# Attention maxima split and turned once per unit of two head pairs; first expert tokens requested in the routing phase; result stored per batch

## What was changed

In the core, a unit's two pairs are now split, turned, copied and stored together (32 columns of maxima where there were 16, one turned block of 96 rows where there were two of 48). They are turned at slot 24 of the unit before, or, for the first unit, after the fills that are done ahead; these are 50 now and not 54. Four loads bring the maxima back, and the unit's first product waits for all four. The first five tiles of tokens are requested by SyncE at the end of the routing phase, into a buffer that lives over both phases. The separate store phase is gone: SyncE stores each batch when VectorE has added its rows.

```diff
-    LEAD, PAIR = 3, 2 * len(P1)
-    TURN_A, TURN_O, TURN_B, TURN_P = 3, 9, 21, 27
-    ROWS = 3
+    PAIR = 2 * len(P1)
+    LEAD, TURN_O, TURN_M, TURN_P = 50, 9, 24, 29
+    ROWS, MROWS = 3, 2 * 2 * TB
...
+        def fill_at(u, q):
+            return SLOTS * u + q + LEAD
...
-            def maxima(j):
-                k = j % 2
-                sp.wait_ge(s_p1r, number["maxima", j] + 1)
-                if j >= 2:
-                    sp.wait_ge(s_nml[k], 32 * (j // 2))
+            def maxima(u):
+                k = u % 2
+                sp.wait_ge(s_p1r, number["maxima", u] + 1)
+                if u >= 2:
+                    sp.wait_ge(s_nml[k], 64 * (u // 2))
                 sp.dma_start(net.nmd[k, :, :], nmT[:, k, :]).then_inc(s_nst, 16)
-                sp.wait_ge(s_nst, 16 * (j + 1))
-                src = net.nmd[k, :, :].rearrange("(l h i) t -> h l (i t)", l=LVL, h=2)
-                for par in range(2):
-                    r = 64 * par + QROWS
-                    sp.dma_start(QS[r:r + LVL, j % (HEADS // 2), :], src[par]).then_inc(s_nml[k], 16)
+                sp.wait_ge(s_nst, 16 * (u + 1))
+                src = net.nmd[k, :, :].rearrange("(l j h i) t -> j h l (i t)", l=LVL, j=2, h=2)
+                for j in range(2):
+                    for par in range(2):
+                        r = 64 * par + QROWS
+                        sp.dma_start(QS[r:r + LVL, (2 * u + j) % (HEADS // 2), :], src[j, par]).then_inc(s_nml[k], 16)
...
-                if f == 0 and hu % 2 == 0:
-                    pe.wait_ge(s_nml[hu // 2], 32 * (u + 1))
+                if f == 0 and hu == 0:
+                    pe.wait_ge(s_nml[u % 2], 64 * (u // 2 + 1))
...
-            for J in range(LEAD):
-                for m in range(PAIR):
-                    pass1(J, m)
-                    if J and m == 3:
-                        turn_maxima(J - 1)
+            for x in range(LEAD):
+                pass1(x)
+            turn_maxima(0)
             for u in range(NUNIT + 1):
                 for q in range(SLOTS):
-                    if q == TURN_A and 2 * u + 2 < NPAIR:
-                        turn_maxima(2 * u + 2)
+                    if q == TURN_M and u + 1 < NUNIT:
+                        turn_maxima(u + 1)
                     if q == TURN_O and u:
                         turn_unit(u - 1, 0)
-                    if q == TURN_B and 2 * u + 3 < NPAIR:
-                        turn_maxima(2 * u + 3)
...
-                if m == PAIR - 1:
-                    split_maxima(J)
+                if J % 2 and m == PAIR - 1:
+                    split_maxima(J // 2)
...
@@ attn_out, SyncE
             for k in range(2):
                 sp.wait_ge(net.s_ar[k], 16 * 2 * TB * (NB // 2))
+            for j in range(XSLOTS):
+                load_tokens(sp, net, j)
...
+def load_tokens(eng, net, j):
+    k = j % XSLOTS
+    r = eng.value_load(net.trow[0:1, j:j + 1], min_val=0, max_val=(NE * NB * S) - BANK)
+    src = net.arena[bass.ds(r, BANK), :].rearrange("(p q) c -> p q c", q=4)
+    eng.dma_start(net.xt[:, k, :, :], src).then_inc(net.s_tl[k], 16)
...
@@ moe, SyncE
-            for j in range(XSLOTS):
-                load_tokens(j)
...
+            if last:
+                for b in range(NB):
+                    sp.wait_ge(s_xd, b + 1)
+                    sp.dma_start(net.out[b].rearrange("(i p) d -> p i d", p=P), net.X[:, b * TB:(b + 1) * TB, :]).then_inc(s_out, 16)
+                sp.wait_ge(s_out, 16 * NB)
...
@@ moe, VectorE
-                for s in range(2):
-                    ch.link(dve.tensor_tensor(X, X, back[:, s, b, :, :], ALU.add))
+                ch.link(dve.tensor_tensor(X, X, back[:, 0, b, :, :], ALU.add))
+                dve.tensor_tensor(X, X, back[:, 1, b, :, :], ALU.add).then_inc(s_xd, 1)
...
-        phase(store)
```

More of the change, by code:

```diff
@@ L358, in attn_core @@
         masked, cmask = sb("masked", [P, ROWS, BANK]), sb("cmask", [P, BANK])
-        nm, nr = sb("nm", [P, 2 * TB]), sb("nr", [P, 2 * TB])
-        nb = sb("nb", [P, 2, LVL, 2 * TB], BF16)
-        nmT = sb("nmT", [LVL * 2 * TB, 2, P], BF16)
+        nm, nr = sb("nm", [P, MROWS]), sb("nr", [P, MROWS])
+        nb = sb("nb", [P, 2, LVL, MROWS], BF16)
+        nmT = sb("nmT", [LVL * MROWS, 2, P], BF16)
         oT = sb("oT", [P, S])
@@ L374, in pass1_turn @@
             return 1 - m % 2, m // 2
+        NFILL = PAIR * NPAIR
+        def fill_at(u, q):
+            return SLOTS * u + q + LEAD
         def rounds():
             number = {}
-            for J in range(LEAD):
-                for m in range(PAIR):
-                    number["fill", J, m] = len(number)
-                    if J and m == 3:
-                        number["maxima", J - 1] = len(number)
+            for x in range(LEAD):
+                number["fill", x] = len(number)
+            number["maxima", 0] = len(number)
             for u in range(NUNIT + 1):
                 for q in range(SLOTS):
-                    J = 2 * u + LEAD + q // PAIR
-                    if q in (TURN_A, TURN_B) and 2 * u + 2 + (q == TURN_B) < NPAIR:
-                        number["maxima", 2 * u + 2 + (q == TURN_B)] = len(number)
+                    if q == TURN_M and u + 1 < NUNIT:
+                        number["maxima", u + 1] = len(number)
                     if q in (TURN_O, TURN_P) and u:
                         number["unit", u - 1, int(q == TURN_P)] = len(number)
-                    if u < NUNIT and J < NPAIR:
-                        number["fill", J, q % PAIR] = len(number)
+                    if fill_at(u, q) < NFILL:
+                        number["fill", fill_at(u, q)] = len(number)
             return number
@@ L398, in turned_maxima @@
         def turned_maxima(n):
-            return ps1[n % ROWS][0:LVL * 2 * TB, 0:P // 2].bitcast(BF16)
+            return ps1[n % ROWS][0:LVL * MROWS, 0:P // 2].bitcast(BF16)
         def diagonals(*fills):
@@ L476, in _ @@
                 sp.wait_ge(s_zero, 1)
-            last = [2 * ((NW * e + NW - 1) // 2) + 3 for e in range(NE)]
-            for j in range(NPAIR):
-                maxima(j)
+            last = [(NW * e + NW - 1) // 2 + 1 for e in range(NE)]
+            for u in range(NUNIT):
+                maxima(u)
                 if prepare:
[L481 to L484, removed]
+                    for c in range(4):
+                        clear_rows(4 * u + c)
+                    if u in last:
+                        e = last.index(u)
                         store_parts(e)
@@ L487, in _ @@
                             load_raw(e + 2)
[L488 to L491, removed]
+                if u and u + GROUPS - 1 < NUNIT:
+                    sp.wait_ge(s_pvf, NF * u)
+                    load_unit(sp, net, u + GROUPS - 1)
             if prepare:
@@ L498, in _, with pass1 @@
         def _(pe):
-            def pass1(J, m):
+            def pass1(x):
+                J, m = divmod(x, PAIR)
                 h2, f = pass1_turn(m)
@@ L503, in pass1 @@
                 r, g = 64 * h2, 2 * k // HPG
-                n = number["fill", J, m]
+                n = number["fill", x]
                 if k % 2 == 0 and m == 0:
@@ L557, in values, with turn_maxima @@
                     ins.then_inc(s_pvf, 1)
-            def turn_maxima(J):
-                n = number["maxima", J]
-                pe.wait_ge(s_nb, J + 1)
+            def turn_maxima(u):
+                n = number["maxima", u]
+                pe.wait_ge(s_nb, u + 1)
                 pe.wait_ge(s_p1r, n - ROWS + 1)
-                pe.transpose(turned_maxima(n), nb[:, J % 2, :, :].rearrange("p l c -> p (l c)"), net.identb[:, :]).then_inc(s_p1f, 1)
+                pe.transpose(turned_maxima(n), nb[:, u % 2, :, :].rearrange("p l c -> p (l c)"), net.identb[:, :]).then_inc(s_p1f, 1)
             def turn_unit(u, half):
@@ L590, in _ @@
                         pass2(u, q // HPG, q % HPG)
-                        J = 2 * u + LEAD + q // PAIR
-                        if J < NPAIR:
-                            pass1(J, q % PAIR)
+                    if fill_at(u, q) < NFILL:
+                        pass1(fill_at(u, q))
                     if q % HPG == 1 and q > 2 * HPG and u < NUNIT:
@@ L627, in _, with reduce_fill @@
             ch = Chain(dve, s_ch)
-            def reduce_fill(J, m):
+            def reduce_fill(x):
+                J, m = divmod(x, PAIR)
                 h2, f = pass1_turn(m)
-                n = number["fill", J, m]
+                n = number["fill", x]
                 dve.wait_ge(s_p1f, n + 1)
@@ L641, in reduce_fill, with split_maxima @@
                 ins.then_inc(s_p1r, 1)
-                if m == PAIR - 1:
-                    split_maxima(J)
[L645 to L651, removed]
+                if J % 2 and m == PAIR - 1:
+                    split_maxima(J // 2)
+            def split_maxima(u):
+                dve.wait_ge(s_p1r, number["fill", 2 * PAIR * (u + 1) - 1] + 1)
+                if u >= 2:
```

(43 more changed lines are left out.)

## What the kernel has to compute

```python
def attention(x, Wq, Wk, Wv, Wo):            # 16 heads of 8, 4 groups of keys and values
    ...
    scores = jnp.einsum('bghsd,bgtd->bghst', Q, K) / jnp.sqrt(jnp.float32(D_K))
    attn = jax.nn.softmax(scores + causal_mask, axis=-1)
    out = jnp.einsum('bghst,bgtd->bghsd', attn, V)
    ...
def moe(x, ...):                             # 8 experts of width 512, top 2 of them per token
    ...
    h = h2 * jax.nn.silu(h1)
    eo = jnp.einsum('ebsf,efd->ebsd', h, W3) + b3[:, None, None, :]
    return jnp.einsum('bse,ebsd->bsd', comb, eo)
x = x + 0.5 * ffn(layernorm(x))
x = x + mamba_block(layernorm(x))
x = x + 0.5 * ffn(layernorm(x))
```

## Baseline

| | before |
|---|---|
| median of 3 runs | 3011.65 us (3006.23 to 3015.38) |
| profiled execution, its own time | 3011.97 us |
| span of its trace | 3010.1 us |
| TensorE matmul busy | 2321.7 us (77%) |
| VectorE busy | 2414.0 us (80%) |
| ScalarE busy | 1563.8 us (52%) |
| GpSimd busy | 1312.4 us (44%) |
| ScalarE exponentials of one core call (576) | 311.1 us busy, 174.3 us idle before them |
| VectorE masked reductions of one core call (512) | 216.3 us busy, 1.9 us idle before them |
| VectorE plain reductions of one core call (256) | 165.5 us busy, 32.1 us idle before them |

### Profiler output for the unedited kernel

One profiled execution on the slowest core, in us unless ns is written; L12 is line 12 of the kernel. 1 busy time (PEld: TensorE's weight loads), 2 busy tenths in 40 slices (PEclk: granted clock), 3 DMA queues, 4 the chain that ended last, 5 costly groups with the idle time before them and its releaser, 6 DMA issues. The chain is left out here.

```text
span 3010.1 us, 38435 instructions
## 1 busy us (share of the span) xinstructions
PE 2321.7 (77%) x12410; PEld 1090.4 (36%) x12410; DVE 2414.0 (80%) x5448; ACT 1563.8 (52%) x2292; POOL 1312.4 (44%) x980
## 2 busy tenths in 40 slices
PE   3688888853995488887987988775688888844995
PEld 1123333242884233333333333232123323243884
DVE  7689999553876589999999999948699999453875
ACT  3167676711663256556656656423177767712663
POOL 3223232154443167777777777743211111154443
PEclk8589999956998689999999999997599999956997
DMA  2323332003774044444443444410100000004774
GB/s 61 101 79 127 107 112 107 32 30 133 228 233 155 8 140 142 146 148 142 146 149 141 146 149 146 147 56 28 65 19 23 22 27 19 2 31 142 233 235 154
DMA packets 120069, 324.22 MB, mean 108 GB/s; under 512 B 32768, under 2 KB 42176, under 8 KB 112960
## 3 DMA queue, kind: packets, MB, share of 16 engines
q1 hardware_dynamic: 108864, 298.84, 29.4%
q0 software_dynamic: 9984, 20.99, 1.9%
q10 hardware_dynamic: 1024, 1.97, 0.2%
HBM read 259.08 MB, written 62.65 MB: 107 GB/s over the span
## 5 line engine op out<-in xcount | busy, mean ns | idle before, releaser
L1674 POOL TENSOR_TENSOR ms_hc<-ms_hs,ms_Cs 128x1024 f32<-128x1024 f32 x256 | 622.2, 2435 | 239.7 <-DVE ms_hs L1648 210.5
L1648 DVE TENSOR_TENSOR_SCAN ms_hs<-ms_dA,ms_psB 128x1024 f32<-128x1024 f32 x256 | 585.4, 2287 | 9.9 <-ACT ms_dA L1570 1.0
L1409 PE MATMUL ms_psY<-ms_hc,identf 128*128 128x512 f32 x1024 | 484.4, 595 | 4.1 <-POOL ms_hc L1674 3.5
L1570 ACT ACTIVATE ms_dA<-ms_delta,ms_negA 128x1024 f32<-128x1024 f32 x256 | 292.3, 1145 | 260.7 <-DVE ms_hs L1648 260.3
L617 ACT ACTIVATE f0c_probs<-f0c_ps 128x512 f32<-128x512 f32 x576 | 311.1, 599 | 174.3 <-PE f0c_ps L528 171.2
L617 ACT ACTIVATE f1c_probs<-f1c_ps 128x512 f32<-128x512 f32 x576 | 311.0, 599 | 159.9 <-PE f1c_ps L528 156.8
L1643 DVE TENSOR_TENSOR ms_psB<-ms_psB,ms_du 128x1024 f32<-128x1024 f32 x256 | 310.1, 1211 | 1.2
L1399 PE MATMUL ms_psB<-ms_bc,sel 96*128 96x512 bf16 x512 | 155.8, 386 | 147.0 <-DVE ms_hs L1648 145.9
L435 POOL TENSOR_SCALAR_AFFINE_SELECT f1c_probs<-f1c_probs 128x512 f32<-128x512 f32 x128 | 79.2, 637 | 405.4 <-ACT f1c_probs L617 405.4
L1409 PEld LDWEIGHTS ms_psY<-ms_hc,identf 128*128 128x128 f32 x1024 | 194.4, 190 | 169.0 <-issue 125.0
L435 POOL TENSOR_SCALAR_AFFINE_SELECT f0c_probs<-f0c_probs 128x512 f32<-128x512 f32 x128 | 79.2, 637 | 362.5 <-ACT f0c_probs L617 362.5
(11 more groups left out here) (414 smaller groups left out, 4367.0 us busy)
## 6 DMA issues: line engine op xcount, KB each, us to landing
ms_Cs<-c_rows SPq DMA_DIRECT2D x256, 512.0 KB, 3.6
f_experts<-expert_parts SPq DMA_DIRECT2D x46, 1536.0 KB, 7.3
token_rows<-f0c_zero SPq DMA_DIRECT2D x64, 272.0 KB, 2.4
expert_parts<-f0c_parts SPq DMA_DIRECT2D x8, 1536.0 KB, 6.9
f0m_xt<-token_rows SPq DMA_DIRECT2D x23, 272.0 KB
f1m_xt<-token_rows SPq DMA_DIRECT2D x23, 272.0 KB, 2.8
f_QS<-q_parts SPq DMA_DIRECT2D x128, 48.0 KB
f_QS<-q_parts SPq DMA_DIRECT2D x192, 32.0 KB
```

Of the source, the lines that this page charges most:

```text
L1409: ins = pe.matmul(psY[:, hf], net.identf[:, :], hc[k % HCR][:, hf], start=(n == 0), stop=(n == NS - 1), skip_group_check=True)
L1570: act.activation(dA[k % DAR][:, :], delta[c][:, :], ACT.Exp, scale=negA[:, c, n:n + 1]).then_inc(s_da, 1)
L1648: dve.tensor_tensor_scan(hs[k % HSR][:, way], dA[k % DAR][:, way], psB[k % 2][:, way], 0.0, ALU.mult, ALU.add).then_inc(s_sc, 1)
L1674: pool.tensor_tensor(hc[k % HCR][:, :], hs[k % HSR][:, :], Cs[k % CR][:, :], ALU.mult).then_inc(s_hc, 1)
```

## Expected

VectorE was taken as the scarce engine of the steady core. Core -21 us (twice -14 + 5.5 - 2), token loads +2 and store -6 summed to -25 us: 2987 us, 8 times in 10 within 2973 to 3004 us.

## Measured

The edit hardly moved the run time (-0.39%).

The changed kernel takes 3000.2 us (median of 9 runs, 2999.17 to 3002.04) against 3011.74 us of the kernel before beside it (9 runs, 3006.23 to 3019.3): a ratio of 0.9961, 95% interval 0.9951 to 0.9972, or 11.5 us less. 25 us less was forecast, and 3000.2 lies inside the stated range, which began at 2973 and ended at 3004; but the gain is less than half of what was forecast, and most of it came from another place: the core fell short by 17 us, and the other two parts gave some 4 us more than forecast.

What follows compares the result with a forecast made beforehand.

Steps and rivals of the forecast that it cites:

- The saving in the steady core: Steady attention core: one split and one copy fewer per unit, 1.1 us a unit, 17.6 over 16, four fifths expected: 14 us per layer.
- VectorE as the scarce engine: Steady attention core: VectorE's score reductions fill most of the time; between 200 and 500 us it idles 22.6 us awaiting TensorE.
- The five short operations: One split of maxima on VectorE: 0.19 us and four of about 0.175 us, with gaps about 1.0 us; wider ones cost little more.
- The stall at the start: Start of each core call: maxima turned after 50 fills, product waits for four loads; TensorE and VectorE stand still 5.5 us.
- Four slots fewer at the end: End of each core call: four slots fewer remain after the last fill, a gain of 2 us.
- The token loads: Routing phase's end: five loads issued ahead of the barrier hold it up by at least what they save, +1 us per layer.
- The store by batch: Kernel's end: only a quarter of the store is left after the last addition, about 3.5 us instead of 9.4, so -6 us.

## Looking back

### Why the prediction was right in direction and wrong in size

The main cause of the measured outcome: the 11.5 us come mostly from the end and the token loads, which alone made the kernel 8.7 us faster (ratio 0.9971, 0.9961 to 0.9981), while the new core, from which 21 us were forecast, brought about 3, which is hardly told from nothing. The core's saving was spent at the ends of its two calls, 3.4 us each, and above all on TensorE's granted clock, which was at 0.50 for longer: 53 us of the stretch from 200 to 540 us and not 31, a mean of 0.92 and not 0.95. With 54 fills ahead instead of 50, and nothing else changed, the mean there was 1.00 and the kernel took 2935.1 us.

- **The saving in the steady core, 1.1 us a unit and 14 us per layer: this is the step that failed.** The shortest unit of before was 27.69 us and the shortest of after 26.50 us, both at full clock: 1.19 us less, 15.5 us in the 13 units behind the first. But these 13 units became only 7.0 and 5.0 us shorter in the two layers, since the clock took the rest: before, the mean unit lay 1.10 us above the shortest in the first layer and 0.92 in the second, after it lay 1.75 and 1.74 above. The prediction wrote "I expect four fifths of it, since some falls into the idle time" and had no term for the clock at all. Forecast were 28 us for both layers, measured 12: that is 16 of the 17 us by which the core fell short. The trace of before already had the sign of it, units of 27.7 and 30.2 us in turn and a mean granted clock of 0.95, and the prediction did not use it.
- **That 1.1 us came so near 1.19 is luck.** VectorE's busy time in a unit at full clock fell by 0.39 us only, as a subtraction that was blocked took 0.44 us of the saving back. Its idle time fell by 0.80 us, where the prediction had expected some of the saving to be lost as idle time; TensorE stood before one turn a unit, 1.31 us, and not before two, 1.17 and 1.37 us. With the subtraction free a unit at full clock took 26.05 us, 1.64 less than before.
- **VectorE as the scarce engine: right, and more so than was said.** With two subtractions and one conversion left out of each split the changed kernel was 88 us faster, for about 1.1 us of work a unit, 35 us in all; with 0.42 us added to each of 32 splits the kernel with 54 fills ahead became 42 us slower, for 13 us of work. When VectorE is late at a split, TensorE first stands still and then, behind most of these stands in the changed kernel, runs at half clock. The Trainium skill, "TensorE: Matmul & The Clock Gate", Part 1, says that the default state is throttled and activity releases the throttle; this case's trace agrees, with a mean of 0.58 over the 8 us behind a stand of 1.79 us.
- **The five short operations, 0.18 us each with small additions: one of them was wrong.** The first subtraction took 0.63 us in place of 0.19, since in 15 of the 16 splits of each layer it met GpSimd's select of 0.64 us and ended with it. With the select made to wait for the split it took 0.19 us and the kernel 2970.5 us, 30 us less, of which 0.44 us in 30 splits are 13. The meeting was made by the move from 54 to 50 fills ahead, which put the split four slots later. The Trainium skill, "SBUF — State Buffer", in "SBUF: two separate sides", states that a VectorE operation with two inputs in SBUF and a GpSimd operation that reads SBUF lock each other out for a whole instruction; the trace agrees: 535.00 to 535.64 us for the one, 535.05 to 535.68 for the other. The last subtraction of a split has two such inputs as well and took 0.19 us, with no select running.
- **The stall at the start, 5.5 us: too large.** With 54 fills ahead, as many as before, the first exponential came 4.3 us later than before (41.1 us after the first fill, not 36.8, in layer 1). With the 50 of the changed kernel it came 1.7 us later, and at the first unit's copy 0.4 and 1.1 us were left.
- **Four slots fewer at the end, worth 2 us: wrong in sign.** The end of a core call grew by 3.4 us in both layers. After the last fill the turn made TensorE stand for 1.79 us, and it then ran mostly at 0.50 of the clock for 8 us. With the turn three slots later the stand was 0.40 us, and 3.7 us came back. Start and end together were forecast to cost 3.5 us a call and cost 3.8 and 4.5: that they come so near is luck, as each was off.
- **The token loads, +1 us per layer: wrong in sign.** They took 4.74 us to issue (5.15 before), and yet TensorE began 1.7 and 1.8 us sooner, 1.3 and 1.0 us after the last issue. The prediction held that issues ahead of the barrier would hold it up by as much as they save or more. They did hold it up, but what they saved was larger: before, 7.2 and 6.8 us passed from the end of the last scatter to the first load, and TensorE began only when that load had landed (at 2757.03 us in layer 2, TensorE at 2757.08); after, it was 2.1 us, and the first tokens had landed 3.5 us before TensorE began in layer 1. What fills the 5 us by which these differ is not shown. The expert phases then took 0.6 and 1.1 us more, as they did with the core of before kept (0.6 and 1.1), so this belongs to the same part; no run explains it.
- **The store by batch, -6 us: right.** From the last sending of rows to the end of the span it was 5.6 us less, and 5.8 us less with the core of before kept.

That VectorE's work at a split decides how long TensorE runs at half clock is shown in both directions: its time taken away, added, and moved. That this goes through TensorE's stand is borne out by the traces: the steady units of the eight traces have 125 falls of the clock, each right behind a stand of at least 0.87 us, and none with the low parts left out, where TensorE never stood above 0.4 us. But a stand is not enough, and what decides whether the clock falls behind it is open. Before, it fell behind 22 of 52 stands of 1.17 or 1.37 us; in the changed kernel behind 24 of 26 of 1.31 us. With 54 fills ahead TensorE stood for 0.94 us in every steady unit and the clock fell once in 26; with the select held back it stood for 0.87 us, at the turn, and the clock fell in 18 of 26. The whole idle time of TensorE in a unit does not decide either: 2.0 us in the one kernel, 1.75 in the other, 3.4 before.

### What to carry to other kernels

Where one engine is nearly full and TensorE waits on it through a short ring, read the granted clock in windows of a few microseconds before pricing a change. A unit that alternates between two lengths is a sign that part of the time is paid at half clock, and then a few tenths of a microsecond of the full engine's work, or where they stand, are worth several times themselves. When a schedule is shifted by a few slots, look also at what the moved work now meets: here four slots put a subtraction under GpSimd's select, and the same change with the old number of fills ahead gave 75 us and not 11. The blocked subtraction itself is only 13 of these 64 us; the rest came mostly with the clock.

### What the runs showed of the hardware that was not expected

A VectorE subtraction of 128x32 elements, 0.19 us alone, took 0.63 us whenever GpSimd's select of 0.64 us had begun just ahead of it. And in a loop in which TensorE was busy for 92% of the time, its granted clock fell behind 24 of 26 stands of 1.3 us, with a mean of 0.62 over 4 us behind one of them, and 0.58 over 8 us behind a stand of 1.79 us. Over one core call this is worth at most some 27 us: it took 487.1 us with a mean clock of 0.92 from 200 to 540 us, and 453.4 us with 1.00 there, and 15 subtractions of 0.44 us more explain 6.6 us of the difference.
